# Three reorderings of small steps and a shift of SBUF placement in a fused perceiver block

## What was changed

It has three parts. (1) A tensor `bc_w` is 16 columns wider and an unused tensor `gap` of 96 columns stands ahead of `xt`; whatever is declared from `xt` on lies 448 bytes further in its partition. The ring, `high` and `ring_low` are declared earlier and keep their place. (2) In the first head, ScalarE loads its function table and waits for the constants before it waits for `x` and issues the load of the mask, and VectorE makes `qpl` (in `x_qp_(0)`) before it waits for the mask and makes `madd`. (3) ScalarE splits the query weights of the fifth unit, counted from zero, three to five small steps earlier, and VectorE does its half before `a_max(2)` and `a_copy_pT(1)` instead of behind them.

```diff
-        bc_w = sb("bc_w", [P, 16])
+        bc_w = sb("bc_w", [P, 32])
         tric = sb("tric", [P, S])
         dts = sb("dts", [P, 8, MH])
         amask = sb("amask", [P, P])
+        sb("gap", [P, 96])
         xt = sb("xt", [P, D])
...
+            nc.scalar.preload_act_table_set("natural_log_exp_and_others")
+            act.wait_ge(s_pool, 6)
             act.wait_ge(L["x"], 16)
             act.dma_start(mask8[:].rearrange("p b s -> p (b s)"), mask.to_broadcast([P, B * S2])).then_inc(L["mask"], 16)
-            nc.scalar.preload_act_table_set("natural_log_exp_and_others")
-            act.wait_ge(s_pool, 6)
             root(1, rs[:, 0:1], moments[:, 1:2], bias=epsc[:, 1:2])
...
             chunk_high(wq_chunk(4))
             a_exp(0)
             a_copy_T(1)
+            chunk_high(wq_chunk(5))
             a_copy_pT(0)
             a_copy_T(2)
             a_exp(1)
             a_copy_o(0)
             a_copy_pT(1)
-            chunk_high(wq_chunk(5))
             a_exp(2)
             chunk_high(wq_chunk(6))
...
             cT_low(0, 0)
             cT_low(0, 1)
+            x_qp_(0)
             dve.wait_ge(L["mask"], 16)
             settled(V.tensor_scalar(madd, mask8, -MASKED, MASKED, ALU.mult, ALU.add))
-            x_qp_(0)
             cT_low(1, 0)
             cT_low(1, 1)
             x_max(0, 0)
...
             a_copy_pT(0)
             a_rope(3)
             a_normalise(1)
+            chunk_low(wq_chunk(5))
             a_max(2)
             a_copy_pT(1)
-            chunk_low(wq_chunk(5))
             for s in range(4, UNITS - 2):
```

## The program it belongs to

```python
x = x + xattn(layernorm(x), ctx, mask)   # 16 query heads, 8 key/value heads of 128; ctx (2, 1024, 256)
x = x + mamba_moe(layernorm(x))          # a Mamba-2 mixer, then 8 experts of width 2048
x = x + attn_moe(layernorm(x))           # 32 heads of 128, 4 key/value heads, rope, causal;
                                         # then 32 experts of width 256 and a shared one

def xattn(text, vision, mask):
    q = (text @ Wq).reshape(B, T_text, 16, 128).transpose(0, 2, 1, 3)
    k = (vision @ Wk)...; v = (vision @ Wv)...          # repeated for 2 query heads each
    scores = jnp.where(mask, q @ k.T / sqrt(128), -jnp.inf)
    return (softmax(scores) @ v) @ Wo

# in attn_moe
h = rmsnorm(hidden, ln1_w)
q = rope((h @ Wq).reshape(B, S, 32, 128), pos)
attn = softmax(where(causal, q @ k.T / sqrt(128), -1e9))
x = resid + (attn @ v) @ Wo
```

## The kernel as it stood

| | |
|---|---|
| median of 3 runs | 633.98 us (633.26 to 635.39) |
| profiled execution | 633.16 us, span 631.4 us |
| granted TensorE clock | 1.0 of full speed |
| TensorE matmul busy | 619.3 us (98%) |
| VectorE busy | 515.5 us (82%) |
| ScalarE busy | 417.5 us (66%) |
| chain that ended last | PE 90%, DVE 4%, ACT 2%, DMA 2%, issue 2% |

### Profiler output for the unedited kernel

The page is one execution under the profiler, slowest core; times in us unless marked ns, Lnnn a source line. Parts: engine busy times, 40 slices in busy tenths (PEclk is TensorE's granted clock), DMA queues, the critical chain, the costliest instruction groups (busy, mean ns, idle before and its releaser), DMA issues.

```text
span 631.4 us, 9380 instructions
## 1 busy us (share of the span) xinstructions
PE 619.3 (98%) x3222; PEld 502.4 (80%) x3222; DVE 515.5 (82%) x734; ACT 417.5 (66%) x547; POOL 11.6 (2%) x24
## 2 busy tenths in 40 slices
PE   7999999999999999999999999998999999999997
PEld 6888999998986788888888888675666788888886
DVE  5776666656887999999999996897767999999996
ACT  4655554446474978887788875537465887787874
POOL 1000000001300000000000000000000000000000
PEclk9999999999999999999999999999999999999999
DMA  8562222200942999999998999675735799999990
GB/s 329 203 282 81 83 83 83 83 29 22 390 182 105 341 342 359 344 335 360 342 352 344 341 361 336 229 281 182 256 134 197 283 340 369 347 364 348 362 343 23
DMA packets 26661, 160.53 MB, mean 254 GB/s; under 512 B 3344, under 2 KB 3472, under 8 KB 10768
## 3 DMA queue, kind: packets, MB, share of 16 engines
q1 hardware_dynamic: 26496, 159.99, 68.0%
q10 hardware_dynamic: 144, 0.26, 0.2%
HBM read 159.97 MB, written 0.26 MB: 254 GB/s over the span
## 4 chain that ended last, share of the span: by engine, by line
PE 90%; DVE 4%; ACT 2%; DMA 2%; issue 2%; DVEq 0%; ACTq 0%
PE PS L453 23%; PE PS L455 22%; PE PS L454 22%; PE PS L927 4%; PE PS L825 2%; PE PS L541 2%; PE PS L476 2%; PE PS L864 2%; DVE ring_low L1458 1%; DMA spare<-in_mask 1%; PE PS L1002 1%; PE PS L704 1%; PE PS L773 1%; PE PS L900 1%; ACT high L1058 1%
## 5 line engine op out<-in xcount | busy, mean ns | idle before, releaser
L1458 DVE TENSOR_TENSOR ring_low<-ring,high 128x2048 fp32r<-128x2048 f32 (+1 forms) x139 | 280.7, 2020 | 4.0 <-ACT high L1058 3.8
L1058 ACT CAST high<-ring 128x2048 fp32r<-128x2048 f32 (+1 forms) x137 | 232.6, 1702 | 8.5 <-PE PS L818 3.8
L453 PE MATMUL PS<-high,nTl 128*128 128x512 f32 x296 | 123.4, 417 | 2.5 <-DVE ring_low L1458 2.5
L454 PE MATMUL PS<-high,nTh 128*128 128x512 f32 x296 | 116.9, 395 | 0.0
L455 PE MATMUL PS<-ring_low,nTh 128*128 128x512 f32 x296 | 116.9, 395 | 0.0
L453 PE MATMUL PS<-high,hTl 128*128 128x512 f32 x182 | 72.2, 397 | 0.0
L455 PE MATMUL PS<-ring_low,hTh 128*128 128x512 f32 x182 | 72.1, 396 | 0.0
L454 PE MATMUL PS<-high,hTh 128*128 128x512 f32 x182 | 72.0, 395 | 0.0
L455 PEld LDWEIGHTS PS<-ring_low,nTh 128*128 128x128 f32 x296 | 55.7, 188 | 13.6
L453 PEld LDWEIGHTS PS<-high,nTl 128*128 128x128 f32 x296 | 55.7, 188 | 13.4 <-issue 2.7
L454 PEld LDWEIGHTS PS<-high,nTh 128*128 128x128 f32 x296 | 55.9, 189 | 10.1
(11 more groups left out here) (292 smaller groups left out, 1005.1 us busy)
## 6 DMA issues: line engine op xcount, KB each, us to landing
ring<-in_w SPq DMA_DIRECT2D x64, 1024.0 KB, 4.8
ring<-in_gu SPq DMA_DIRECT2D x33, 1024.0 KB, 7.0
ring<-in_dn SPq DMA_DIRECT2D x33, 512.0 KB, 6.8
ring<-in_wq SPq DMA_DIRECT2D x8, 1024.0 KB, 4.9
ring<-in_wo SPq DMA_DIRECT2D x8, 1024.0 KB, 4.8
qk_sb<-in_qk SPq DMA_DIRECT2D x8, 640.0 KB, 3.9
vo_sb<-in_vo SPq DMA_DIRECT2D x8, 640.0 KB, 3.9
ring<-in_in_w SPq DMA_DIRECT2D x4, 1024.0 KB, 8.6
```

The costliest lines, as they stand in the source:

```text
L453: mm(dst, sl, mh, start=start, stop=False, **kw)
L454: mm(dst, sh, mh, start=False, stop=False, **kw)
L1058: nc.scalar.copy(high[:, c % HIGHS, 0:n], ring[:, c % SLOTS, 0:n]).then_inc(hi_ready, 1)
L1458: return V.tensor_tensor(dst, src, hi.bitcast(F32), ALU.subtract)
```

## Expected

TensorE, busy for 98% of the span, was taken as the bound, so only its waits or matmuls count. 633.98 - 1.8 (self-attention) - 0.65 (first head) = 631.5 us; predicted 631.4 us, range 629.4 to 633.5 us.

## Timing with the edit

Faster: a run takes 1.6% less time than it did.

The changed kernel takes 623.79 us (median of 4 runs, 623.56 to 625.02) against 633.62 us before (633.16 to 635.39): ratio 0.9842, 95% interval 0.9822 to 0.9862. It is 9.8 us faster, nearly four times the 2.6 us that were forecast. The profiled execution took 625.02 us with a span of 623.3 us, 8.1 us less than the span before.

A forecast was written before the change was run, and what follows sets the result against it.

The forecast's parts named there:

- the price of zero for the placement: Whole kernel: where a tile begins does not show in TensorE's matmul pace, so the shift changes the time by zero.
- Self-attention: Fifth query chunk: the earlier split fits ScalarE's idle time and removes TensorE's 2.04 us wait, net gain about 1.8 us.
- The slip of 0.25 us: Self-attention: row maximum and low copy of the probabilities slip 0.2 to 0.3 us behind the low half, delaying the value product.
- First head: First head: `qpl` (0.69 us) leaves the queue behind the mask, shortening VectorE's chain to the exponential; net gain 0.65 us.
- The way to the other side: Serial stretches between blocks: new addresses slow some 30 us of VectorE and ScalarE work by 10%, 3 us; chance of slower 0.05.

The follow-up runs named there:

- down weights alone: Only `hTh` and `hTl` moved to 384 bytes beyond a multiple of 512, against the kernel before: 632.38 us against 633.71 (ratio 0.9969).

## Afterwards

### Why the prediction was right on the waits and wrong on the time

**The main cause.** The forecast was 631.4 us; the kernel took 623.79. The cause of most of the gain is the shift of placement, which the forecast priced at zero. It makes consecutive 512-column matmuls start 226.7 ns apart once settled (mean of the expert stages 228.4 ns) in place of 233.0 ns. With the placement alone and the order of before the kernel took 627.07 us against 634.04; with the four tiles that TensorE loads as weights moved alone, 628.28 us; with the reorderings alone 630.48 us. Some executions of the kernels that keep the wait of self-attention also have a fall of the granted clock behind it (below). Among those without it, the placement alone gave 6.6 us and the reorderings alone 2.7 us, and together they gave 9.4 us.

**The step that failed.** The step is the price of zero for the placement; the runs showed 6.6 us in its place. The forecast said that where a tile begins does not show in the pace of TensorE, because two neighbouring matmuls, one streaming a tile that stays and one a tile that moves, started 0.23 and 0.24 us apart. That was wrong in two ways. It looked at the streamed operand alone, while the weights of both matmuls lay at 448 bytes beyond a multiple of 512. While one matmul streams, the weights of the next are loaded, and what matters is how the places of these two reads differ: by 320 bytes modulo 512 in the first of the two, by 0 in the second, and by the 256 of the changed kernel in neither. This row of the time line before, a load that starts with the matmul at 17.41 us, shows that they run at once:

```profile
17.41 0.19 PEld L453 LDWEIGHTS PS<-high,qpl 128*128 128x128 f32 x1
```

When the streamed buffers were moved by 64 bytes instead, from 128 to 192, with the weights left at 448, the pace was the fast one and the kernel took 628.43 us against 633.71. With the weight tiles at 0 and the stream at 128 it stayed slow (mean pitch 232.9 ns, 633.50 us). The distance of 256 bytes modulo 512 is the fast one of the three tried. And the comparison was too coarse: the starts were read to 0.01 us, and a hundredth of a microsecond on each of the 1,434 matmuls of this kind with `nTh`, `nTl`, `hTh` or `hTl` as weights (3 x 296 and 3 x 182) is 14 us, more than five times the forecast gain of 2.6 us. The Trainium skill, "TensorE: Matmul & The Clock Gate", section "Step-by-step: what each phase is for", says that TensorE reads the streamed operand and the weights through two independent ports and that loading the next weights takes no read bandwidth from the running matmul. By that the placement would cost nothing. The measurement differs and decides: no idle time of the engine shows between the matmuls, but 4.6 ns of each on average, and 6.3 once settled, depend on how far the weights lie from the stream. Which part of the reading costs them is not shown.

**Self-attention: right, a little small.** The forecast was that splitting the query weights of the fifth unit earlier fits into idle time of ScalarE and gives back 1.8 us of a wait of 2.04 us. The wait is gone in the trace. With the reorderings alone the stage took 66.7 us against 69.0, a gain of 2.2 us. The slip of 0.25 us that had been taken off for the low copy of the probabilities did not show: that copy began 19.67 us into the stage before and 19.68 us with the reorderings alone. The forecast had no term for the clock, which can fall to half behind this wait: with the placement alone it did so in the trace, and seven matmuls followed each other at 427 ns. A mean granted clock of 0.997 marks the executions that had it: 6 of 13 of the kernel before (median 634.99 us, against 633.18 us of the others) and none of the 8 with the wait removed.

**First head: the mechanism borne out by one trace, hidden in the changed kernel.** The forecast was that the first exponential comes 0.65 us sooner, as VectorE makes `qpl` (0.69 us) ahead of its wait for the mask and no longer behind it. With the reorderings alone it came 0.72 us sooner (17.18 against 17.90 us). With the old order and the context landing at 6.6 us it came at 18.1 to 18.2 us in three other traces, so single executions differ by up to 0.3 us and the 0.72 us is rough. In the trace of the changed kernel it came 0.40 us later, since the first piece of the context landed at 8.15 us in place of 6.51. With the placement alone it landed near 7.45 us, with the reorderings alone at 6.49. With the four weight tiles moved to 384 it landed at 6.61 us, with the same tiles at 0 at 9.33, and in both the context lay at the same address. So the load varies by more than this on its own, and whether the new addresses matter as well stays open.

**The way to the other side.** It was that new addresses slow the operations of VectorE and ScalarE between the blocks by 3 us in all; the 634.6 us given for it should read 634.5, 3 us on top of 631.5. They did not slow them: the large split of VectorE takes 2019 ns on average (2020 before) and the large cast of ScalarE 1703 ns (1702). The serial stretches ahead of the self-attention, behind it and at the end took 14.7, 12.9 and 3.6 us before and after.

**The sum.** In the profiled executions the two stages of experts gave 3.5 + 2.7 us, self-attention 2.5 us, and all that comes ahead of the experts' down matmuls lost 0.6 us: the 8.1 us between the spans.

### What to carry to other kernels

Where TensorE is busy for almost the whole span, read the pitch of its matmuls in ns before anything else: 5 ns on each of 1,434 matmuls was worth more here than a wait of 2 us. If it alternates between two values or never settles, move the tiles loaded as weights against the streamed buffers with an unused tensor and look again; here 64 bytes, from 320 to 256 modulo 512, did it. It is the distance of the two that is set, so any tensor added between them can undo it. And look at the granted clock of every execution before medians are compared: here up to 1.8 us hung on it.

### What the runs showed of the hardware

- The pitch of 512-column float32r matmuls, each with a weight load of its own, depends on the distance between the stream and the weights in the partition: at 256 bytes modulo 512 it settles at 226.7 ns, at 320 it alternates between 231 and 236 ns (mean 233.0), at 384 it swings between 229 and 241 ns (mean 232.9). Whether it is 512 or 256 that it repeats by, these three distances do not tell, no other was tried for a whole stage, and why the distance matters is open. The Trainium skill, "TensorE: Matmul & The Clock Gate", section "Wait — 56ns, not 53.3ns?", states 215.7 ns for back-to-back matmuls of this width at the full clock; no run here came to that.
- The fast pace is something the stream of matmuls falls into. Behind the first matmul after each transposition five to nine pitches lie between 224 and 236 ns, and then they are equal to 1 ns, but for the last ahead of the next transposition. A matmul's own pair of reads is not all that counts: in cross attention one matmul in three streams a tile at the very place of the weights that are loaded meanwhile, before and after, and its median pitch is 237 ns in the kernel before and 231 ns in the changed one (64 of them in each trace).
- A wait of TensorE of 2 us may cost more than itself. In three of the six traces that still had it (placement alone, four weight tiles, down weights alone) the granted clock fell to half behind it and seven matmuls followed each other at 427 ns; in the traces of the kernel before, with the weights at 0, and with the streamed buffers moved it did not fall. It is a matter of the execution and not of the kernel: all three kernels whose trace does not show it have other executions at 0.997 or 0.996, the kernel before 6 of 13. With the wait removed, none of 8 executions is below 0.999.
